# A graph layer and a mixture of experts: the first normalise moved from VectorE to GpSimd, ScalarE's guesses and weight leads moved in its order

## The chip, the cores and the metric

The kernel runs on one core of a Trainium2 chip. The metric is the device time of one execution in microseconds (us), the median of several runs; lower is better. Engines are named as the profile names them: PE is TensorE, DVE is VectorE, ACT is ScalarE, POOL is GpSimd, SP is SyncE, which only issues transfers.

## The reference

The input is x, 16 graphs of 512 nodes by 128 features, and an adjacency matrix of 512x512 for each graph. The first half of the layer is this (the argument x is the layernorm of the input, and layernorm is applied once more inside):

```python
xn = (x - mu) * rsqrt(var + 1e-5) * gamma + beta
s_out, s_in = rsqrt(adj.sum(1)), rsqrt(adj.sum(2))      # 0 where the sum is 0
neighbor = (eye - s_out[:, :, None] * adj * s_in[:, None, :]) @ xn
x = x_in + softplus(xn @ W_self + neighbor @ W_neigh)
```

The second half is a mixture of 8 experts over the 8192 tokens of layernorm(x): logits by a gate, the two best experts with a softmax over their two logits, and for each of the two relu(x W1 + b1) W2 + b2, width 256, weighted and added to x.

## The kernel before

The kernel has two stages. The **graph stage** goes over the 16 graphs in a software pipeline, and the **tile stage** goes over 92 tiles of 128 tokens, sorted by the pair of experts that each token chose.

In the graph stage each engine has its own function `graphs(i, g0, g1, ...)`, which is called for step i with g0 = graph i, g1 = graph i - 1 and so on (`pipeline`, L291). An engine works strictly in the order in which its function lists the work, and engines meet only through semaphores. The steps numbered here as roots are DVE's steps. What matters for one graph g:

- `statistics(g)` (DVE, step g) takes mean and variance of the rows of x_s; `normalise(g)` (DVE, step g + 1, L762) writes u_rows, four tensor_scalar operations of 128x128, and raises u_ready. `turn_u` (PE) transposes u_rows into PSUM, ACT copies it out (`u_out`), and PE projects it. SP waits for u_ready before it loads the x_s of the graph two further on.
- A reciprocal root is a guess on ACT, exp(-0.5 ln v), and one Newton step on DVE. `guess(Root(i, g1, g3, g5))` (ACT, L576) does one pair of activations for three arguments together: the row variances of g1, the degrees of g3, and the variances of the second layernorm of g5. `root(Root(...))` (DVE, L779) is the Newton step, three dependent operations L742 to L744, and writes s_deg (L788) from the degrees.
- ACT's `parts_out` (L613) needs s_deg of the same step, `softplus` gives ln_ready, on which DVE's `first_sum` (L813) waits. `lead_x` (L637) writes the leading half-precision part of the normalised second input, on which DVE's `split` (L901) waits.
- `choose(c)` (DVE, L856) picks the two experts for a group of graphs: 14 dependent small operations. Groups are (0, 1), (2, 3) up to (12, 13), then (14) and (15). So a choice falls into steps 6, 8, up to 18, and into 19 and 20. `weave` issues choose and the other chain (normalise, second_normalise, statistics) alternately.
- `scatter(g)` (POOL, L540) writes the rows of graph g to their sorted places in four indirect transfers; pay has a ring of four graphs. Before it, `count_tokens` writes token numbers.
- `lead_of_weights` (ACT, L653) makes the leading half-precision part of the weights, four pieces for each layer, and `rest_of_weights` (DVE) the remainder, in steps 16, 17, 19 and 20.

The order by hand of ACT in a step before the change is: guess, evacuate(g2, 2), parts_out, evacuate(g2, 3), softplus, sum_rows, (gate_exp where a choice was made), u_out, evacuate(g1, 0), lead_x, evacuate(g1, 1), x1_out, and after steps 8 to 11 a lead of weights of layer 1.

In the tile stage PE turns the rows of a tile, runs the first layer into bank_h and the second into bank_y. ACT writes hh, the leading part of the relu, and DVE `rest_h` (L1065) writes hl, the remainder; DVE also adds the experts' outputs (ya, yo) and copies one expert's weights, L1086. A wait written by `after(...)` shows as line 305. hh and hl have three buffers; `lead_h` on ACT waits for y_made of the tile three back before it writes hh, and `rest_h` waits for the same before it writes hl.

Of the kernel before, what the change touches and what calls it, by code (L numbers as in the profile page):

```python
# [14 lines left out]
P = 128  # L15
EPS = 1e-5

def gnn_moe_kernel(nc, x, adj, gamma, beta, w_self, w_neigh, w_gate, b_gate, bias_gate, w1, b1, w2, b2, out):
# [27 lines left out]
    with ExitStack() as ctx:  # L46
# [301 lines left out]

        QUARTERS = 4
        RESTS = 2 * QUARTERS  # L350
        RESTS_AT = {B: (0, 2), B + 1: (2, 4), B + 3: (4, 6), B + 4: (6, 8)}
        U = 4
        PADS = 2
# [122 lines left out]
        def _(pool):  # L476
# [57 lines left out]
            def count_tokens(g):  # L534

                after(pool, scattered[g.ring], 16 * T * g.lap)
                pool.tensor_tensor(pay[g.ring][:, :, TOKEN].bitcast(I32), pay[g.ring][:, :, TOKEN].bitcast(I32), step4[:],
                                   ALU.add).then_inc(token_ready, 1)
# [9 lines left out]
                        sorted_rows[:, :], bass.IndirectOffsetOnAxis(ap=slot_all[:, g.ring, t:t + 1], axis=0),  # L548
                        pay[g.ring][:, t, :], None).then_inc(scattered[g.ring], 16)

            def graphs(i, g0):
                count_tokens(g0)
                scatter(g0)

            constants()
            pool.wait_ge(pool_c, POOL_ALL)
            pool.wait_ge(dve_c, DVE_PEAK)
            pool.partition_all_reduce(peak_all[:], peak3[:], P, RMAX).then_inc(peak_ready, 1)
            pipeline(B, 1, graphs)

            for n in range(TILES):
                pool.wait_ge(yo_ready, n + 1)
# [5 lines left out]
        def _(act):  # L568
# [74 lines left out]
            def x1_out(g):  # L643
                act.wait_ge(x1_t_made, g.n + 1)
                after(act, logits_made, g.n - 1)
                act.activation(x1_t[g.par][:], bank_x[:], ACT.Copy).then_inc(x1_t_ready, 1)
# [15 lines left out]
            def graphs(i, g0, g1, g2, g3, g4, g5):  # L662

                c5, alone = group_done(g5), i > B
                if i > 0:
                    guess(Root(i, g1, g3, g5))
                if g2:
                    evacuate(g2, 2)
                if g3:
                    parts_out(g3, 0)  # L670
                    parts_out(g3, 1)
                if g2:
                    evacuate(g2, 3)
                if g4:
                    softplus(g4)
                if g1:
                    sum_rows(g1)
                if g5 and alone:
                    lead_x(g5)
                if c5:  # L680
                    gate_exp(c5)
                if g2:
                    u_out(g2)
                if g1:
                    evacuate(g1, 0)
                if g5 and not alone:
                    lead_x(g5)
                if g1:
                    evacuate(g1, 1)
                if g4:  # L690
                    x1_out(g4)

            def between(i):
                if 8 <= i < 8 + QUARTERS:
                    lead_of_weights(i - 8, 1)
                if i in (B + 2, B + 3):
                    for q in range(QUARTERS // 2 * (i - B - 2), QUARTERS // 2 * (i - B - 1)):
                        lead_of_weights(q, 0)
# [32 lines left out]
        def _(dve):  # L731
# [14 lines left out]
            def statistics(g):  # L746
# [8 lines left out]
                for t in range(T):  # L755
# [2 lines left out]
                s.close()  # L758
                dve.tensor_scalar(root_of_rows(g)[:, 0, 0:T], mv[g.par][:, :, 1], 1.0 + EPS, EPS * EPS,
                                  ALU.mult, ALU.add).then_inc(var_ready, 1)  # L760

            def normalise(g):  # L762
                after(dve, u_t_made, g.n - 1)
                dve.wait_ge(root_steps, 3 * (g.n + 1))
                for t in range(T):
                    last = dve.tensor_scalar(u_rows[g.par][:, t, :], x_s[g.par][:, t, :], mv[g.par][:, t, 0:1],
                                             root_of_rows(g)[:, 3, t:t + 1], ALU.subtract, ALU.mult)
                    if t < T - 1:
                        yield
                last.then_inc(u_ready, 1)  # L770

            def degrees(g):

# [172 lines left out]
            def graphs(i, g0, g1, g2, g3, g4, g5, g6):  # L946

                c5, c6, alone = group_done(g5), group_done(g6), i > B + 1
                if g6 and alone:
                    split(g6)  # L950
                weave(g5 and second_norm(g5), c6 and place(c6), c6 and share(c6))
                if g4:
                    combine(g4)
                if g6 and not alone:
                    split(g6)
                if 0 < i < B + 5:
                    root(Root(i, g1, g3, g5))
                if g4:
                    outer(g4)
                if g5:  # L960
                    scale_logits(g5)
                weave(c5 and choose(c5),
                      in_turn(g1 and normalise(g1), g5 and second_normalise(g5), g0 and statistics(g0),
                              i in RESTS_AT and rest_of_weights(*RESTS_AT[i])))
                if g4:
                    first_sum(g4)
                if g2:
                    degrees(g2)
# [95 lines left out]

            def rest_h(g):  # L1065
                dve.wait_ge(hh_ready, g.n + 1)
                after(dve, y_made, g.n - (HS - 1))
                dve.scalar_tensor_tensor(out=hl[g.h][:], in0=bank_h[g.par][:], scalar=0.0, in1=hh[g.h][:],  # L1068
                                         op0=ALU.max, op1=ALU.subtract).then_inc(hl_ready, 1)

# [259 lines left out]
```

## Time and profile before

| | |
|---|---|
| median of 3 runs | 400.36 us (400.26 to 401.82) |
| the profiled execution | 401.21 us, its span 399.1 us |
| busy PE, DVE, ACT, POOL | 329.3, 342.0, 291.4, 171.4 us |
| share of the span | 83%, 86%, 73%, 43% |
| graph stage | to about 225 us |
| tile stage | from about 225 us to the end |

The busy time of an engine is the time in which it runs an instruction; register work, waits and the issuing of DMAs are not in it. All times in the rows are from the start of the span.

### The profile page before, as it was taken

The page shows a single profiled execution, that of the slowest core. Times are in us where ns is not written, and L with a number is a line of the kernel's source. Part 1 is how long each engine was busy: PE and PEld are TensorE (multiplying, and loading weights), DVE is VectorE, ACT ScalarE, POOL GpSimd, SP SyncE. Part 2 cuts the span into 40 slices and gives each one's busy share as a digit, 9 for nine tenths or more (in the row PEclk, how much of TensorE's full clock was granted, in tenths as well). Part 3 has the DMA queues.
Part 4 walks back from the last instruction along what each step waited for, and adds up shares of the span by engine and source line. Part 5 has one row for each costly group of instructions (what it writes and reads, how often), then busy time and mean ns, then how long its engine had stood idle before and what let it go on. Part 6 is the DMA issues. An engine that isn't in the chain of part 4 may idle for free.

```text
span 399.1 us, 13117 instructions
## 1 busy us (share of the span) xinstructions
PE 329.3 (83%) x3995; PEld 303.5 (76%) x3995; DVE 342.0 (86%) x1294; ACT 291.4 (73%) x767; POOL 171.4 (43%) x303
## 2 busy tenths in 40 slices
PE   2696998978988888979951299999999999999970
PEld 1585888878877788867631199999999999999960
DVE  2968999998999999999898669989998989999970
ACT  4497997979899797966431188888888878787830
POOL 8300005344160715335174215555565556565660
PEclk9999999999999999999975579999999999999996
DMA  6895454646474554503021354555555544333200
GB/s 214 295 306 166 147 168 129 225 145 204 166 253 158 203 204 148 167 30 106 15 94 53 104 145 123 162 159 161 154 153 168 159 146 138 89 88 82 58 2 0
DMA packets 51641, 56.74 MB, mean 142 GB/s; under 512 B 6636, under 2 KB 39814, under 8 KB 51601
## 3 DMA queue, kind: packets, MB, share of 16 engines
q1 hardware_dynamic: 44578, 43.41, 35.9%
q0 software_dynamic: 6016, 12.74, 9.0%
q8 instruction: 16, 0.26, 0.3%
q10 hardware_dynamic: 1008, 0.14, 0.2%
q14 instruction: 23, 0.19, 0.2%
HBM read 39.68 MB, written 18.41 MB: 146 GB/s over the span
## 4 chain that ended last, share of the span: by engine, by line
PE 37%; DVE 25%; ACT 15%; issue 12%; DMA 4%; SPq 2%; ACTq 2%; POOL 1%; DVEq 1%; POOLq 0%
PE bank_a L1274 6%; PE bank_a L1275 5%; PE bank_a L1276 5%; ACT unread L595 4%; ACT adj_t L604 3%; DVE pre L799 2%; DVE x L841 2%; PE bank_p L1291 2%; PE bank_p L1290 2%; PE bank_p L1292 2%; PE bank_g L1292 2%; PE bank_g L1291 2%; PE bank_g L1290 2%; PE bank_z L1145 2%; ACT sv L625 2%
## 5 line engine op out<-in xcount | busy, mean ns | idle before, releaser
L563 POOL DMA_INDIRECT out_dram<-yo,rows_in x92 | 90.6, 985 | 76.4 <-issue 45.5
L547 POOL DMA_INDIRECT sorted_rows<-pay_all,slot_all x64 | 64.9, 1014 | 113.0 <-DVE pay_all L897 96.4
L1068 DVE SCALAR_TENSOR_TENSOR hl<-bank_a,hh 128x512 f16<-128x512 f32 x92 | 63.6, 691 | 16.0 <-PE bank_p L1292 4.6
L710 ACT ACTIVATE hh<-bank_a 128x512 f16<-128x512 f32 x92 | 54.9, 597 | 27.5 <-PE bank_a L1276 26.7
L1145 PE MATMUL bank_z<-sv,adj_t 128*128 128x128 f32 x512 | 63.2, 277 | 10.3 <-ACT sv L625 10.3
L1274 PE MATMUL bank_a<-xt,w_two 128*128 128x128 f16 x368 | 68.1, 222 | 2.9 <-ACT xt L704 2.1
L1145 PEld LDWEIGHTS bank_z<-sv,adj_t 128*128 128x128 f32 x512 | 59.5, 192 | 13.4 <-ACT sv L625 12.6
L1275 PE MATMUL bank_a<-xt,w_two 128*128 128x128 f16 x368 | 67.9, 222 | 0.0
L1276 PE MATMUL bank_a<-xt,w_two 128*128 128x128 f16 x368 | 67.9, 222 | 0.0
L715 ACT ACTIVATE w_two<-w_all 128x512 f32 x92 | 58.2, 632 | 9.2 <-DVE table L1060 9.0
L1116 PE MATMUL bank_a<-ident,adj_s 128*128 128x128 f32 x256 | 42.1, 290 | 7.5 <-DMA adj_s<-in_adj_dram 7.5
L1274 PEld LDWEIGHTS bank_a<-xt,w_two 128*128 128x128 f16 x368 | 36.4, 99 | 7.5 <-ACT xt L704 4.9
L1116 PEld LDWEIGHTS bank_a<-ident,adj_s 128*128 128x128 f32 x256 | 32.6, 152 | 10.5 <-POOL pay_all L498 6.3
L1086 DVE COPY w_two<-w_all 128x1024 f16 x92 | 38.9, 423 | 0.8 <-DVE b_all L943 0.7
L595 ACT ACTIVATE unread<-adj_s 128x512 bf16<-128x512 f32 x64 | 39.3, 618 | 0.0
L604 ACT ACTIVATE adj_t<-bank_a 128x512 f32<-128x512 f32 x64 | 38.2, 598 | 0.6 <-PE bank_a L1116 0.2
L1275 PEld LDWEIGHTS bank_a<-xt,w_two 128*128 128x128 f16 x368 | 36.4, 99 | 0.4
L1276 PEld LDWEIGHTS bank_a<-xt,w_two 128*128 128x128 f16 x368 | 36.6, 99 | 0.0
L1290 PE MATMUL bank_p<-w_two,hl 128*128 128x128 f16 x184 | 36.4, 220 | 0.0
L1291 PE MATMUL bank_p<-w_two,hh 128*128 128x128 f16 x184 | 36.3, 220 | 0.0
L1290 PE MATMUL bank_g<-w_two,hl 128*128 128x128 f16 x184 | 36.2, 219 | 0.0
L1291 PE MATMUL bank_g<-w_two,hh 128*128 128x128 f16 x184 | 36.2, 219 | 0.0
(226 smaller groups left out, 967.1 us busy)
## 6 DMA issues: line engine op xcount, KB each, us to landing
adj_s<-in_adj_dram SPq DMA_DIRECT2D x15, 1024.0 KB, 6.0
rows_in<-sorted_rows SPq DMA_DIRECT2D x92, 130.0 KB
x_s<-in_x_dram SPq DMA_DIRECT2D x16, 256.0 KB, 5.9
xr_s<-in_x_dram SPq DMA_DIRECT2D x16, 256.0 KB, 5.9
sorted_rows<-blank_rows SPq DMA_DIRECT2D x29, 130.0 KB
out_dram<-yo,rows_in POOLq DMA_INDIRECT x92
adj_s<-in_adj_dram SPq DMA_DIRECT2D x4, 256.0 KB, 5.5
w1f<-in_L_ffn_W_dram SPq DMA_DIRECT2D x1, 1024.0 KB, 8.4
```

The source lines that it names most:

```text
L547: pool.indirect_dma_start(sorted_rows[:, :], bass.IndirectOffsetOnAxis(ap=slot_all[:, g.ring, t:t + 1], axis=0), pay[g.ring][:, t, :], Non ...
L563: pool.indirect_dma_start(out_rows, bass.IndirectOffsetOnAxis(ap=rows_in[:, n % RING, TOKEN:TOKEN + 1].bitcast(I32), axis=0), yo[n % U][:] ...
L595: last = act.activation(unread[:, t, :], adj_s[g.par][:, t, :], ACT.Copy, accum_out=deg[g.par][:, 0, t:t + 1])
L715: act.activation(words_of(w_two[g.w][:, 1:2]), words_of(w_all[:, bass.ds(second, 1)]), ACT.Copy).then_inc(w_placed_too, 1)
L1068: dve.scalar_tensor_tensor(out=hl[g.h][:], in0=bank_h[g.par][:], scalar=0.0, in1=hh[g.h][:], op0=ALU.max, op1=ALU.subtract).then_inc(hl_re ...
L1116: last = pe.transpose(bank_a[t % 2][:, r * P:(r + 1) * P], adj_s[g.par][:, r, t * P:(t + 1) * P], ident[:])
L1145: last_mm = pe.matmul(bank_z[:, r * P:(r + 1) * P], adj_t[g.par][:, t, r * P:(r + 1) * P], sv[g.par][:, t, :], start=(t == 0 and r == 0), ...
L1274: pe.matmul(o, rest, xt[g.par][:, 0, :], start=True, stop=False)
L1275: pe.matmul(o, lead, xt[g.par][:, 1, :], start=False, stop=False)
L1276: last_mm = pe.matmul(o, lead, xt[g.par][:, 0, :], start=False, stop=True)
L1290: pe.matmul(o, rest, w_lead, start=False, stop=False)
L1291: pe.matmul(o, lead, w_rest, start=False, stop=False)
```

## The change

Four edits. `normalise` moves from DVE to POOL and takes its place there ahead of the scatter of a graph, which now belongs to step g + 7 instead of following only its own waits; the maximum over partitions of the weights' peaks moves between POOL's steps 3 and 4. ACT's guess for step i + 1 is issued in step i: behind x1_out, or, in steps 7, 9, up to 17, where no choice is made, between evacuate(g1, 0) and lead_x. The leads of weights of layer 1 move from the end of steps 8 to 11 into steps 9, 11, 13 and 15, ahead of parts_out. In the tile stage `rest_h` loses its wait for y_made.

```diff
+        LEADS_AT = (9, 11, 13, 15)
@@ gpsimd
-            def graphs(i, g0):
-                count_tokens(g0)
-                scatter(g0)
+            def normalise(g):
+                after(pool, u_t_made, g.n - 1)
+                pool.wait_ge(root_steps, 3 * (g.n + 1))
+                for t in range(T):
+                    last = pool.tensor_scalar(u_rows[g.par][:, t, :], x_s[g.par][:, t, :], mv[g.par][:, t, 0:1],
+                                              root_of_rows(g)[:, 3, t:t + 1], ALU.subtract, ALU.mult)
+                last.then_inc(u_ready, 1)
+
+            def graphs(i, g0, g1, g2, g3, g4, g5, g6, g7):
+                if g1:
+                    normalise(g1)
+                if g7:
+                    count_tokens(g7)
+                    scatter(g7)
+
+            def between(i):
+                if i == 3:
+                    pool.wait_ge(dve_c, DVE_PEAK)
+                    pool.partition_all_reduce(peak_all[:], peak3[:], P, RMAX).then_inc(peak_ready, 1)
-            pool.wait_ge(dve_c, DVE_PEAK)
-            pool.partition_all_reduce(peak_all[:], peak3[:], P, RMAX).then_inc(peak_ready, 1)
-            pipeline(B, 1, graphs)
+            pipeline(B, 8, graphs, between=between)
@@ scalar
-                if i > 0:
-                    guess(Root(i, g1, g3, g5))
                 if g2:
                     evacuate(g2, 2)
+                if i in LEADS_AT:
+                    lead_of_weights(LEADS_AT.index(i), 1)
...
                 if g1:
                     evacuate(g1, 0)
+                early = i > 5 and not c5
+                if early and i < B + 4:
+                    guess(Root(i + 1, g0, g2, g4))
                 if g5 and not alone:
                     lead_x(g5)
                 if g1:
                     evacuate(g1, 1)
                 if g4:
                     x1_out(g4)
+                if not early and i < B + 4:
+                    guess(Root(i + 1, g0, g2, g4))
             def between(i):
-                if 8 <= i < 8 + QUARTERS:
-                    lead_of_weights(i - 8, 1)
@@ vector
-            def normalise(g):
...
-                      in_turn(g1 and normalise(g1), g5 and second_normalise(g5), g0 and statistics(g0),
+                      in_turn(g5 and second_normalise(g5), g0 and statistics(g0),
                               i in RESTS_AT and rest_of_weights(*RESTS_AT[i])))
@@
             def rest_h(g):
                 dve.wait_ge(hh_ready, g.n + 1)
-                after(dve, y_made, g.n - (HS - 1))
```

## Rows read from the trace of the kernel before

**Rows 1.** Windows: stretch, length, busy PE, PEld, DVE, ACT, POOL, clock, DMA, GB/s.
```profile
135.00:155.00 20.00, 18.24 (x167) 17.22 (x167) 18.96 (x95) 17.80 (x55) 6.70 (x9) 1.00 0.60 202
```
**Rows 2.** Waits, 60 to 180 us: total, times, longest.
```profile
DVE roots L742 <- ACT roots L586: 3.6, 5, 1.1
```
**Rows 3.** Timeline of DVE (start, duration, idle before in brackets): roots, steps 12 to 14.
```profile
120.27 0.18 DVE L742 SCALAR_TENSOR_TENSOR roots<-roots 128x16 f32<-128x16 f32 x1 [1.13 <-ACT roots L586]
...
132.75 0.17 DVE L742 SCALAR_TENSOR_TENSOR roots<-roots 128x16 f32<-128x16 f32 x1
...
142.57 0.17 DVE L742 SCALAR_TENSOR_TENSOR roots<-roots 128x16 f32<-128x16 f32 x1 [0.42 <-ACT roots L586]
```
**Rows 4.** Timeline of ACT, step 13 and the start of 14.
```profile
133.65 0.38 ACT L621 ACTIVATE p_s<-bank_p 128x256 f32<-128x256 f32 x1 [1.87 <-issue]
...
136.47 0.63 ACT L635 ACTIVATE soft<-soft 128x512 f32<-128x512 f32 x1
...
140.50 0.62 ACT L641 ACTIVATE pay_all<-x 128x512 f16<-128x512 f32 x1
...
142.07 0.22 ACT L584 ACTIVATE roots<-roots 128x16 f32<-128x16 f32 x1
...
142.44 0.58 ACT L604 ACTIVATE adj_t<-bank_a 128x512 f32<-128x512 f32 x1
```
**Rows 5.** Timeline of DVE, the same stretch.
```profile
134.19 1.10 DVE L766 TENSOR_SCALAR u_rows<-x_s,mv,roots 128x128 f32<-128x128 f32 x4
135.21 1.18 DVE L841 TENSOR_SCALAR x<-pay_all,mv,roots 128x128 f32<-128x128 f32 x4
...
137.73 0.69 DVE L817 TENSOR_TENSOR pay_all<-soft,xo 128x512 f32<-128x512 f32 x1
...
139.78 0.17 DVE L832 TENSOR_SCALAR roots<-mv 128x4 f32<-128x4 f32 x1
...
141.47 0.68 DVE L905 SCALAR_TENSOR_TENSOR pay_all<-x,pay_all 128x512 f16<-128x512 f32 x1
```
**Rows 6.** Timeline of DVE, choose: step 14 woven, step 18 alone.
```profile
144.10 0.22 DVE L866 TENSOR_TENSOR lo<-lo,gate_bias 128x64 f32<-128x64 f32 x1
...
148.96 0.16 DVE L879 TENSOR_TENSOR w<-m 128x8 f32<-128x8 f32 x1
...
190.35 0.23 DVE L872 SCALAR_TENSOR_TENSOR l<-eq,lo 128x64 f32<-128x64 f32 x1
190.61 0.22 DVE L873 TENSOR_REDUCE m<-l 128x8 f32<-128x64 f32 x1
```
**Rows 7.** Timelines of POOL and DVE, 5 to 9 us and 73 us.
```profile
5.65 0.96 POOL L497 MEMSET pay_all<- 128x1040 f32 x1
5.77 0.87 DVE L759 TENSOR_SCALAR roots<-mv 128x4 f32<-128x4 f32 x1
8.29 0.29 POOL L511 TENSOR_SCALAR_AFFINE_SELECT centre<-centre 128x128 f32<-128x128 f32 x1 [0.15 <-POOL upto L510]
...
73.14 0.68 DVE L905 SCALAR_TENSOR_TENSOR pay_all<-x,pay_all 128x512 f16<-128x512 f32 x1
73.36 0.51 POOL L537 TENSOR_TENSOR pay_all<-pay_all,step 128x4 int32<-128x4 int32 x1
```
**Rows 8.** Timeline of DVE, statistics of graph 3.
```profile
27.33 0.88 DVE L751 BATCH_NORM_STATS2 st<-x_s 128x6 f32<-128x128 f32 x4 [3.28 <-DMA x_s<-in_x_dram]
```
**Rows 9.** Timelines of ACT and DVE, steps 17 and 18.
```profile
184.22 0.60 ACT L646 ACTIVATE x_t<-bank_x 128x512 f32<-128x512 f32 x1 [0.81 <-PE bank_x L1154]
185.09 0.24 DVE L832 TENSOR_SCALAR roots<-mv 128x4 f32<-128x4 f32 x1
```
**Rows 10.** Timeline of PE, one tile and the next one's start.
```profile
314.01 0.22 PE L1274 MATMUL bank_a<-xt,w_two 128*128 128x128 f16 x1
...
315.54 0.22 PE L1292 MATMUL bank_p<-w_two,hh 128*128 128x128 f16 x1
315.63 0.22 PE L1274 MATMUL bank_a<-xt,w_two 128*128 128x128 f16 x1
```

More of the change, by code:

```diff
@@ L760, in statistics @@
                                   ALU.mult, ALU.add).then_inc(var_ready, 1)
-            def normalise(g):
[L763 to L770, printed above, removed]
             def degrees(g):
```

## The prediction

> **What bounds the kernel now.** I read the table of windows first, then the waits, then the timelines of DVE and ACT over two steps, with the code beside them. In the 20 us from 135 us, a stretch of the graph stage, DVE is busy 18.96 us, ACT 17.80, PE 18.24 and POOL 6.70 [rows 1]: DVE leads, ACT is close behind, POOL has room. The waits between 60 and 180 us name only one stall of DVE: roots L742 waits for the guess of ACT L586, 3.6 us in 5 cases [rows 2]. The steps of the loop alternate. From an even step's root to the next odd one is 132.75 - 120.27 = 12.48 us (the choice of experts lies in it), from an odd root to the next even one 142.57 - 132.75 = 9.82 us; ahead of the even roots DVE stood idle 1.13 us (in the two pairs in which a lead of weights ran just before) and 0.42 us (in the others) [rows 3]. So DVE's own order sets the end of the even-to-odd stretch, and ACT that of the odd-to-even one. ACT in turn has 1.87 us idle ahead of p_s in an odd step, waiting for the degrees' roots [rows 4].
>
> **Normalise leaves DVE, odd steps.** Four L766 take 1.02 us (134.19 to the start of L841 at 135.21, [rows 5]). That doesn't all come through: first_sum L817, at 137.73, needs the softplus, whose Ln ends at 136.47 + 0.63 = 137.10 [rows 4]. So at most 0.60 us of it reaches L817 and what follows. And then ACT is late: L832 is ready at 139.78 + 0.17 = 139.95 and split L905 starts at 141.47 [rows 5], while ACT's lead_x, which split needs, starts at 140.50 [rows 4].
>
> **The early guess, odd steps.** It goes ahead of lead_x, at 140.50. Its argument was ready at 139.95, so it doesn't wait even if DVE gains nothing. The pair of activations costs some 0.37 us of ACT (L584 starts at 142.07, ACT's next work at 142.44 [rows 4]), so lead_x ends near 140.50 + 0.37 + 0.62 = 141.5, just where split wants it (141.47). DVE's 0.42 us idle goes; split may wait 0.0 to 0.1 us. ACT is now the bound here, and normalise's 1.02 us is spare. I take 0.42 us for each of 5 odd-to-even stretches (roots 8, 10, 12, 14, 16): 2.1 us.
>
> **Leads of weights.** Layer 1's four leads stood behind steps 8 to 11, and two of them lay ahead of a root that waited: 1.13 - 0.42 = 0.71 us [rows 3], 1.4 us in all. Now all four stand in odd steps ahead of parts_out, where ACT idles 1.87 us [rows 4]. After the change about 1.0 us of idle is left there beside the lead, since the root comes earlier; the cover holds. Gain 1.4 us. If the cover failed, it would cost 0.7 us each, four times.
>
> **Normalise leaves DVE, even steps.** There it is woven with choose. L866 at 144.10 to L879 at 148.96 is 4.86 us [rows 6]. Without the four operations the later fillers move up and three more steps of choose run alone. A choose step alone takes 190.61 - 190.35 = 0.26 us [rows 6]. Laying out the chain again: four steps with x (0.40, 0.38, 0.39, 0.59, the last with a first st behind it), three with st (0.33), one with mv (0.40), one with the variance (0.33), then 0.26, 0.26, 0.20: 4.20 us. It gains 0.65 us, not 1.02. ACT's wait for the choice goes with it. Six stretches (roots 7 to 17): 3.9 us, before what POOL takes back.
>
> **What POOL's four operations cost.** The trace has no POOL tensor_scalar of this shape. The nearest row by size is the affine select of 128x128 at 0.29 us [rows 7]; four make 1.2 us. By the code PE turns u_rows only after the last transposes of the next adjacency, most of a 10 us step later, so their length alone costs nothing, nor does their place ahead of the scatters: scatter of graph g now starts after the root of step g + 7, and its ring is wanted in step g + 8. SP's load of the next x_s waits for u_ready, but has two steps.
> But POOL and DVE shut each other out. A DVE tensor_scalar on 128x4 that takes 0.17 us elsewhere (L832, [rows 5]) took 0.87 us at 5.77, beside POOL's memset of 5.65 to 6.61; and POOL's tensor_tensor on 128x4 took 0.51 us at 73.36, until DVE's L905 of 73.14 to 73.82 was over [rows 7]. After a root DVE runs just such operations: xo, x L841, the two-input steps of choose. Bounds for DVE's loss per step: below nothing has no reason; nothing, if POOL's operations slip beside reduces, statistics and PSUM reads; 1.2 us, if POOL's run keeps DVE out throughout. Where one L537 fell beside four L841 they took 1.18 us, the four L766 of the same shape 1.10 [rows 5]: 0.08 for one tiny operation; four longer ones make 0.3 to 0.6. I take 0.45. It leaves 0.2 us per even step, 1.2 us over six; in odd steps the spare 1.02 us absorbs it.
> The Trainium skill (SBUF — State Buffer, "Who interferes with whom") says that the shared ports are an exclusive lock, taken by DVE's 2-port modes, tensor_scalar among them, and by DVE operations with two SBUF inputs against GpSimd's reads. By that rule each of POOL's four is paid in full wherever DVE has no other kind of work: the second rival below. The trace agrees in kind (0.87 for 0.17 us); whether a run of four lets DVE in between it doesn't show.
>
> **The ends of the stage.** First steps: normalise(0) now runs on POOL, just free of its constants; u_ready rises 0.3 to 0.6 us later, SP's queue behind it (x_s, W2, the blank rows, the next x_s) shifts, and DVE waits on that load: 3.28 us idle at 27.33 [rows 8]. Cost 0.5 us. The peak's reduce queues behind normalise(2), long done by then. Steps 2 to 6: ACT-bound, nothing. Step 17: the guess is early too, but its argument comes at 185.09 + 0.24 = 185.33, and x1_out, which began at 184.22, falls behind it, to 185.7 [rows 9]. PE's gate waits for it ahead of the folds and the last product: between nothing and 1.5 us, and since PE has two projections to do first I take 0.4. Steps 18 and 19: the guess goes ahead of the leads; root 20 had a lead (0.7 us) before its guess, gain 0.3 beside the wait for its argument. Together -0.6 us.
>
> **The tile stage.** rest_h loses its wait for y_made. DVE's queue is nearly full there, so a wait less can shorten its tile. But PE is right behind: 27 steps of matmul from 314.01 to 315.54, 0.057 each, and 0.09 us to the next tile at 315.63 [rows 10]. Only 0.035 us a tile can be won, 84 tiles in the loop: 2.9 us at most; nothing, if that gap is PE's own waits; a loss has no reason, as y_made of that tile is implied by hh_ready. I take the middle, 1.5 us.
>
> **Sum.** 2.1 + 1.4 + 1.2 - 0.6 + 1.5 = 5.6 us. The profiled execution took 401.21 us (span 399.1), so it would take 395.6; the median shown is 400.36, 0.85 lower, so 394.8 us. What is about 0.5% (2 us) can't be told from no change.
>
> **Rivals.**
> (1) POOL slips in for free, and PE's gap closes wholly: 2.1 + 1.4 + 3.9 - 0.6 + 2.9 = 9.7 us, 390.7 us. For it: choose has gaps between its dependent steps and many reduces. Against: L841 was slowed even by one tiny POOL operation.
> (2) DVE is kept out for POOL's whole run, 1.2 us: even steps 6 x (0.65 - 1.2) = -3.3; odd steps lose the 0.2 us beyond 1.02, -1.0. Sum 2.1 + 1.4 - 3.3 - 1.0 - 0.6 + 1.5 = 0.1 us: 400.3, no change. For it: at 5.77 DVE got in only at the memset's end.
> (3) Slower: the same place, but POOL's operation with two scalars takes 0.5 us (1.7 times the select's 0.29 [rows 7]), run 2.0 us. Even steps 6 x (0.65 - 2.0) = -8.1; odd steps 5 x -1.0 = -5.0; 3.5 - 13.1 - 0.6 + 1.5 = -8.7: 409.1 us. It decides from a run of about 1.2 us in which DVE is shut out.
> (4) Nothing of the tile stage and 0.65 us wholly eaten: 2.1 + 1.4 - 0.6 = 2.9 us, 397.5; I count it to my forecast.
>
> **Numbers.** Forecast with (4) 0.52, (1) 0.18, (2) 0.17, (3) 0.13. Forecast's own spread 392.5 to 398.5; a tenth of it falls within 0.5%, some of (2) falls to either side. Faster 0.68, same 0.18, slower 0.14. Range 390.5 to 402.
>
> **What would show it.** DVE idle ahead of even roots gone, odd-to-even roots 9.4 us apart in all pairs; even-to-odd 12.3 (11.8 for (1), 13 for (2), 13.8 for (3)); L841 and two-input steps of choose stretched beside POOL's u_rows for the lock; POOL's u_rows near 0.3 us each; split waiting for lead_x; the leads inside ACT's idle ahead of p_s; a tile each 1.59 us. Wrong, if u_ready reaches PE or SP late, if ACT's guess waits for L832 in odd steps, or if tiles keep 1.62 us.

## The result: 1.6% faster, by other sums than predicted

The changed kernel takes 394.06 us (median of 4 runs, 392.50 to 394.80) against 400.63 us of the kernel before in the same series: ratio 0.9835, 95% interval 0.9806 to 0.9864. The forecast was 394.8 us. The profiled execution took 392.50 us with a span of 390.8 us; that of before took 401.21 us with a span of 399.1. So the two profiled executions lie 8.7 us apart and the medians 6.6: the first lies 1.6 us under its median, the second 0.6 us over. The cuts below are of this pair; together they make 8.4 us.

I cut both executions at four events of DVE's timeline, which later serve for every experiment: the root of step 6, the root of step 17, the first and the last hl of the tile stage (92 tiles). A root is the start of its first DVE instruction.

| stretch | before, us | after, us | moved | predicted |
|---|---|---|---|---|
| start to root 6 | 51.91 | 54.96 | +3.05 | +0.5 |
| root 6 to root 17 | 126.15 | 120.68 | -5.47 | -4.7 |
| root 17 to first hl | 53.49 | 53.53 | 0.0 | +0.1 |
| first hl to last hl | 153.03 | 147.03 | -6.00 | -1.5 |

The steps alternate as forecast. Timeline of DVE after the change, steps 13 and 14 (line numbers of the later kernels are shifted: roots is L760 here, split L913, the gate's logits L861, choose L874 to L887):

```profile
131.65 0.17 DVE L760 SCALAR_TENSOR_TENSOR roots<-roots 128x16 f32<-128x16 f32 x1
...
133.06 1.20 DVE L849 TENSOR_SCALAR x<-pay_all,mv,roots 128x128 f32<-128x128 f32 x4
...
140.37 0.69 DVE L913 SCALAR_TENSOR_TENSOR pay_all<-x,pay_all 128x512 f16<-128x512 f32 x1 [0.49 <-ACT pay_all L656]
140.98 0.17 DVE L760 SCALAR_TENSOR_TENSOR roots<-roots 128x16 f32<-128x16 f32 x1
...
142.66 0.19 DVE L861 TENSOR_TENSOR lo<-bank_l,roots 128x32 f32<-128x32 f32 x1 [0.29 <-PE bank_l L1168]
142.89 0.23 DVE L874 TENSOR_TENSOR lo<-lo,gate_bias 128x64 f32<-128x64 f32 x1
...
147.13 0.17 DVE L887 TENSOR_TENSOR w<-m 128x8 f32<-128x8 f32 x1
147.33 0.39 DVE L888 TENSOR_TENSOR pick<-codes,m 128x224 bf16<-128x224 f32 x1
```

The root at 140.98 no longer waits; it comes 9.33 us behind the odd one [rows 3: 9.82]. Choose takes 147.13 - 142.89 = 4.24 us [rows 6: 4.86]; I had laid out 4.20. L849 beside GpSimd's rows takes 1.20 us for four [rows 5: 1.18]. But two new waits stand here: split waits 0.49 us for lead_x, and ahead of choose DVE waits 0.29 us for the gate's product of PE. The waits of DVE from 60 to 180 us; the wait of [rows 2] is gone from the list:

```profile
DVE pay_all L913 <- ACT pay_all L656: 2.4, 5, 0.5
DVE pay_all L825 <- ACT soft L650: 1.5, 5, 0.4
DVE lo L861 <- PE bank_l L1168: 1.3, 5, 0.3
```

ACT, same steps: the lead lies inside the idle time ahead of p_s (1.05 us are left of 1.87, [rows 4]), and the guess at 139.37 doesn't wait:

```profile
130.60 0.87 ACT L674 ACTIVATE w_all<-w2f,scale_f 128x512 f16<-128x512 f32 x1
132.52 0.38 ACT L636 ACTIVATE p_s<-bank_p 128x256 f32<-128x256 f32 x1 [1.05 <-issue]
...
139.37 0.21 ACT L599 ACTIVATE roots<-roots 128x16 f32<-128x16 f32 x1
139.61 0.22 ACT L601 ACTIVATE roots<-roots 128x16 f32<-128x16 f32 x1
139.73 0.61 ACT L656 ACTIVATE pay_all<-x 128x512 f16<-128x512 f32 x1
```

POOL's groups from 60 to 180 us (instructions, busy us, mean ns, idle time ahead of them) show what no row of before could: u_rows takes 947 ns each on average beside DVE, where I had put 0.29 us:

```profile
L548 POOL DMA_INDIRECT sorted_rows<-pay_all,slot_all x45 | 45.6, 1012 | 13.4 <-issue 10.1 <-POOL pay_all L538 3.4
L556 POOL TENSOR_SCALAR u_rows<-x_s,mv,roots 128x128 f32<-128x128 f32 x40 | 37.6, 947 | 19.4 <-PE bank_x L1130 11.4 <-DVE roots L762 7.8
```

And the start. This is the chain that ended last in the changed kernel, between 30 and 50 us ("issue": nothing that the profile shows was waited for):

```profile
29.66 2.20 DVE peak L1004
31.86 1.79 issue
33.66 0.36 POOL peak_all L570
34.01 0.10 POOLq L556 x2
34.11 8.59 issue
42.70 0.86 POOL u_rows L556
...
43.65 2.99 POOL u_rows L556 x3
...
46.66 2.54 DMA x_s<-in_x_dram
...
49.22 0.88 DVE st L769 x4
```

Root 4 starts at 33.39 us and is complete at 33.96, yet normalise(3) starts at 42.70: 8.59 us pass between the all-reduce and GpSimd's next ordinary instruction. SP's load of the next x_s waits for it, and the statistics for that load. The two short entries of GpSimd's queue (POOLq) at 34.01 us, with which this hole begins, are these:

```profile
L556 POOLq MODIFY_POOL_CONFIG  x2: 83/83/83, 34.0 to 34.0; - x2
```

The reduce was followed by such a hole before the change too, behind the same pair of instructions at 31.7 us. The token numbers of graph 0 were queued behind it there, and their scatter starts only at 62 us:

```profile
41.22 0.19 POOL L537 TENSOR_TENSOR pay_all<-pay_all,step 128x4 int32<-128x4 int32 x1 [9.48 <-issue]
```

The hole isn't all of the start. Root 3, which comes before the reduce, already stands at 23.45 us instead of 22.23. The first eight u_rows end at 19.99 us on GpSimd, on VectorE they ended at 18.49, and SP's loads of x_s wait for them.

### The profile page after: what moved, and what is told of

Read it like the earlier page. It is cut to its first block, busy times and chain, and to the rows that moved or that the text cites. A ratio compares the mean times of both kernels' runs of the same rounds, so it can differ in the third digit from the quotient of the medians.

```text
span 390.8 us, 13035 instructions
## 1 busy us (share of the span) xinstructions
PE 324.4 (83%) x3995; PEld 302.2 (77%) x3995; DVE 329.1 (84%) x1230; ACT 291.3 (75%) x767; POOL 230.4 (59%) x367
## 4 chain that ended last, share of the span: by engine, by line
PE 39%; DVE 23%; issue 12%; ACT 9%; POOL 6%; DMA 5%; SPq 3%; ACTq 1%; POOLq 0%; DVEq 0%
PE bank_a L1281 5%; PE bank_a L1283 5%; PE bank_a L1282 5%; DVE x L849 3%; ACT unread L610 3%; PE bank_p L1298 2%; PE bank_p L1297 2%; PE bank_p L1299 2%; DVE pre L807 2%; PE bank_g L1298 2%; PE bank_g L1299 2%; PE bank_g L1297 2%; DMA x_s<-in_x_dram 2%; DVE st L832 2%; POOL u_rows L556 2%
## 5 line engine op out<-in xcount | busy, mean ns | idle before, releaser
L548 POOL DMA_INDIRECT sorted_rows<-pay_all,slot_all x64 | 64.1, 1002 | 34.3 <-issue 15.9
L556 POOL TENSOR_SCALAR u_rows<-x_s,mv,roots 128x128 f32<-128x128 f32 x64 | 58.0, 913 | 38.5 <-DVE roots L762 18.0
L1152 PE MATMUL bank_z<-sv,adj_t 128*128 128x128 f32 x512 | 63.1, 277 | 11.0 <-ACT sv L640 11.0
L1152 PEld LDWEIGHTS bank_z<-sv,adj_t 128*128 128x128 f32 x512 | 59.5, 192 | 13.9 <-ACT sv L640 13.1
L1281 PE MATMUL bank_a<-xt,w_two 128*128 128x128 f16 x368 | 67.3, 221 | 2.1 <-ACT xt L722 1.6
L1283 PE MATMUL bank_a<-xt,w_two 128*128 128x128 f16 x368 | 67.3, 221 | 0.0
L1282 PE MATMUL bank_a<-xt,w_two 128*128 128x128 f16 x368 | 67.2, 221 | 0.0
L1093 DVE COPY w_two<-w_all 128x1024 f16 x92 | 39.8, 433 | 0.8 <-DVE b_all L951 0.7
```

What stands on the lines that cost most here:

```text
L548: pool.indirect_dma_start(sorted_rows[:, :], bass.IndirectOffsetOnAxis(ap=slot_all[:, g.ring, t:t + 1], axis=0), pay[g.ring][:, t, :], Non ...
L556: last = pool.tensor_scalar(u_rows[g.par][:, t, :], x_s[g.par][:, t, :], mv[g.par][:, t, 0:1], root_of_rows(g)[:, 3, t:t + 1], ALU.subtrac ...
L1152: last_mm = pe.matmul(bank_z[:, r * P:(r + 1) * P], adj_t[g.par][:, t, r * P:(r + 1) * P], sv[g.par][:, t, :], start=(t == 0 and r == 0), ...
L1281: pe.matmul(o, rest, xt[g.par][:, 0, :], start=True, stop=False)
L1282: pe.matmul(o, lead, xt[g.par][:, 1, :], start=False, stop=False)
L1283: last_mm = pe.matmul(o, lead, xt[g.par][:, 0, :], start=False, stop=True)
```

## The experiments

Eleven more kernels and one repetition ran, each beside the kernel before (its medians: 400.33 us with the first four, 400.42 with the next four, 399.85 with the next three, 400.06 with the last). All cuts, in us, are from the one profiled execution of each:

| kernel | median | ratio, 95% | root 6 | 6 to 17 | 17 to hl | hl to hl | 
|---|---|---|---|---|---|---|
| e1 wait of rest_h gone | 395.24 | 0.9884 (0.986-0.9909) | 51.43 | 126.13 | 53.76 | 147.38 |
| e2 rows on GpSimd alone | 401.24 | 1.0035 (1.0017-1.0054) | 55.22 | 123.11 | 53.17 | 152.70 |
| e3 ScalarE's edits alone | 398.81 | 0.9973 (0.9953-0.9993) | 50.55 | 124.35 | 54.22 | 153.45 |
| e4 reduce behind step 4 | 401.25 | 1.0021 (1.0001-1.0041) | 59.23 | 120.72 | 53.75 | 147.17 |
| a0 changed kernel again | 394.47 | 0.9835 (0.9799-0.9871) | 55.22 | 120.70 | 55.24 | 148.29 |
| e8 VectorE's rows 0 to 3 | 388.26 | 0.9712 (0.9685-0.9739) | 50.62 | 120.63 | 53.57 | 146.60 |
| e9 guess behind lead_x | 390.49 | 0.9761 (0.9732-0.9789) | 51.15 | 122.62 | 52.63 | 148.35 |
| e10 more on GpSimd | 398.19 | 0.9961 (0.9934-0.9988) | 55.24 | 125.03 | 58.32 | 146.96 |
| e7 another wait instead | 400.37 | 1.001 (0.999-1.0031) | 50.66 | 126.13 | 53.30 | 152.13 |
| e5 early guess alone | 399.96 | 0.9989 (0.9968-1.001) | 51.50 | 124.33 | 55.54 | 153.42 |
| e6 leads alone | 399.64 | 0.998 (0.9965-0.9996) | 51.07 | 124.70 | 55.51 | 152.52 |
| e11 two more edits | 388.39 | 0.9703 (0.968-0.9725) | 51.37 | 120.61 | 52.71 | 147.47 |

Three of these executions lie far from the median of their kernel, so their cuts don't stand for it: that of e4 took 397.16 us, the fastest of twelve, that of e10 401.84, the slowest of twelve, and that of e5 401.41 us.

**e1: the wait alone.** The kernel before with

```
             def rest_h(g):
                 dve.wait_ge(hh_ready, g.n + 1)
-                after(dve, y_made, g.n - (HS - 1))
```

> The kernel before with one edit: rest_h no longer waits for y_made. Theory A (the prediction as recorded: the gap between tiles on PE is all that can be won, 0.035 us a tile): 1.5 us faster, 2.9 at most; the graph stage unchanged. Theory B (the two traces: last hl less first hl shrank from 153.0 to 147.0 us, and 20 us of the tile stage hold 348 matmuls for 335): the missing wait alone is worth 5 to 6 us, as it also removes stalls of PE at the turns of the loop; time near 395, ratio 0.985 to 0.988. Theory C (those 6 us come from something else, as the code's other place or the clock after the graph stage): less than 1 us.

It is worth 4.6 us by the ratio, 5.65 by the cut hl to hl, with the graph stage unchanged: theory B, if a little under its 5 to 6 us. Where it comes from, the groups of DVE's hl between 260 and 360 us show (idle time ahead of them and what ended it), first of before, then of e1:

```profile
L1068 DVE SCALAR_TENSOR_TENSOR hl<-bank_a,hh 128x512 f16<-128x512 f32 x60 | 41.5, 691 | 8.6 <-PE bank_p L1292 3.7 <-PE bank_g L1292 1.1
```
```profile
L1067 DVE SCALAR_TENSOR_TENSOR hl<-bank_a,hh 128x512 f16<-128x512 f32 x62 | 42.8, 690 | 5.2 <-ACT hh L710 3.5 <-issue 0.3
```

62 tiles instead of 60 fit in 100 us. The median from hl to hl was 1.63 us and is 1.57. DVE, not PE, set the pace before: between 240 and 368 us hh lay ready 0.41 us before hl started (median), and hl started 0.08 us behind the end of yo, in e1 0.02 us. And PE stood more often than my one pair of tiles [rows 10] showed: between 240 and 368 us the starts of two matmuls lay 0.15 us or more apart 24 times before (7.5 us in all) and 9 times in e1 (3.6 us).

**e7: another wait in its place.** Did DVE wait for y_made, or did the wait itself cost?

```
-                after(dve, y_made, g.n - (HS - 1))
+                dve.wait_ge(xt_ready, 1)
```

> The kernel before with rest_h's wait for y_made replaced by a wait for xt_ready >= 1, which holds long before. Theory W (the wait itself costs time on VectorE's queue, whatever it waits for, since its condition always held): as slow as before, ratio 0.998 to 1.002, hl to hl 1.63 us. Theory Y (VectorE did wait for y_made, or the sum in a register that the wait needed cost the time): as fast as without it, ratio about 0.988, hl to hl 1.57.

As slow as before: theory W. By DVE's own order the condition of the wait that was dropped always held (first_expert had waited for a later y_made one tile earlier), so what cost time is one more wait on the queue ahead of hl. From the start of yo to that of hl, e7 and then the changed kernel:

```profile
291.35 0.34 DVE L1081 SCALAR_TENSOR_TENSOR yo<-bank_p,rows_in,ya 128x128 f32<-128x128 f32 x1
291.77 0.69 DVE L1068 SCALAR_TENSOR_TENSOR hl<-bank_a,hh 128x512 f16<-128x512 f32 x1
292.38 0.34 DVE L1074 SCALAR_TENSOR_TENSOR ya<-bank_g,rows_in 128x128 f32<-128x128 f32 x1
```
```profile
304.50 0.35 DVE L1088 SCALAR_TENSOR_TENSOR yo<-bank_p,rows_in,ya 128x128 f32<-128x128 f32 x1
304.87 0.69 DVE L1075 SCALAR_TENSOR_TENSOR hl<-bank_a,hh 128x512 f16<-128x512 f32 x1
305.48 0.34 DVE L1081 SCALAR_TENSOR_TENSOR ya<-bank_g,rows_in 128x128 f32<-128x128 f32 x1
```

0.42 against 0.37 us here. The median between 240 and 368 us is 0.43 us in e7 and in the kernel before, 0.37 in the changed kernel and 0.36 in e1: 0.06 us. The other three intervals of DVE's tile (hl to ya, ya to w_two, w_two to yo) have the same medians in all of them.

**e2: normalise on GpSimd alone.** The diff is the part of the change that moves normalise (with the reduce behind step 3); ACT's order and rest_h's wait are those of before.

```
-                      in_turn(g1 and normalise(g1), g5 and second_normalise(g5), ...
+                      in_turn(g5 and second_normalise(g5), ...
...
+            def graphs(i, g0, ..., g7):
+                if g1:
+                    normalise(g1)
```

> The kernel before with normalise alone moved to GpSimd (and the peak's reduce behind step 3): guesses, leads and rest_h as before. Theory A (recorded: 1.2 us from the even steps less 0.5 at the start): 0.7 us faster. Theory B (start costs 3.0 us by root 6, seen at the roots of the changed kernel; each choice is 0.6 us shorter, six times 0.6 = 3.7, as DVE is hardly kept out): 0.7 us faster too, but made of -3.7 and +3.0: roots 6 to 17 should shrink by 3 to 4 us against the kernel before, and root 6 come 3 us late. Theory C (lock: DVE pays 0.45 us a step): roots 6 to 17 shrink by 1.2 us only, and the kernel comes out 2 us slower than before.

0.35% slower, where both A and B had it 0.7 us faster. The cuts are near those of theory B: root 6 to 17 gains 3.0 us, the start loses 3.3. Its waits of DVE, 60 to 180 us, say why 3.0 and not more: part of what DVE wins it waits away for the guess (5.0 us instead of 3.6, [rows 2]).

```profile
DVE roots L757 <- ACT roots L601: 5.0, 5, 1.4
DVE pay_all L822 <- ACT soft L650: 1.6, 5, 0.4
```

**e3, e5, e6: ScalarE's edits.** On the kernel before; e3 has both parts, e5 the first, e6 the second.

```
-                if i > 0:
-                    guess(Root(i, g1, g3, g5))
...
+                early = i > 5 and not c5
+                if early and i < B + 4:
+                    guess(Root(i + 1, g0, g2, g4))
...
+                if not early and i < B + 4:
+                    guess(Root(i + 1, g0, g2, g4))
```
```
+                if i in LEADS_AT:
+                    lead_of_weights(LEADS_AT.index(i), 1)
...
-                if 8 <= i < 8 + QUARTERS:
-                    lead_of_weights(i - 8, 1)
```

> The kernel before with ScalarE's edits alone: early guess, and leads behind the choice in steps 9, 11, 13, 15. normalise stays on DVE. Theory A (recorded terms 2.1 + 1.4 - 0.1): 3.4 us faster, odd-to-even roots 9.4 us apart. Theory B (choice starts when TensorE's gate is there, and the gate hangs on x1_out behind the guess, not on the root): leads 1.4 us, guess 0.1 us a pair, less 0.7 us at step 18: 1 to 2 us faster; the even roots come 0.4 us earlier but the wait for the gate ahead of the first choose step grows by as much.

> The kernel before with the early guess alone. Theory A (recorded: 0.42 us for each of 5 odd-to-even stretches, less 0.4 in step 17): 1.7 us faster. Theory B (the even roots come 0.4 us earlier, but choose waits as much longer for TensorE's gate): under 0.5 us either way, choice to choice 22.3 us as before.

> The kernel before with layer 1's leads moved to steps 9, 11, 13 and 15, behind the choice. Both theories: the two roots that waited 1.13 us wait 0.42, 1.4 us faster (ratio 0.9965), choice to choice 22.3 us in all steps instead of 23.0 in two. If the choice is bound by the gate and not by the root, the two long periods shrink all the same, since the lead stood ahead of x1_out's queue too.

From the first step of choose to that of the next choice (five gaps from 53 to 166 us; before 22.33, 23.01, 23.01, 22.30, 22.31 us): e6 has 22.34, 22.31, 22.29, 22.30, 22.31; e5 22.26, 22.24, 22.22, 22.22, 22.23; e3 22.26, 22.23, 22.22, 22.24, 22.23. So the early guess is worth 0.08 us a pair beside the two collisions, and the leads nothing once the guess is early: it is queued ahead of the lead then, wherever the lead stands. My 2.1 and 1.4 us counted one thing twice: root 6 to 17 gains 1.8 us in e3, 1.8 in e5 and 1.45 in e6. Where the 0.42 us went, the wait of DVE in e5 says, with the roots' own wait gone:

```profile
DVE lo L856 <- PE bank_l L1164: 1.5, 5, 0.3
```

As an addition to the kernel before, e3 gains 1.1 us by the ratio (predicted 3.4), e6 0.8; e5 can't be told from no change. Its executions fall into two groups, 398.2 to 399.1 us with a granted clock of 0.947 to 0.952 over the span, and from 400.8 us up with 0.930 to 0.936, so its median weighs the clock more than the edit (see a0). e3 loses 0.8 us between roots 18 and 19 (12.95 instead of 12.17 us), the price of x1_out behind the guess in step 17 that I had put at 0.4.

**e4: the reduce behind step 4.** The changed kernel with

```
-                if i == 3:
+                if i == 4:
```

> The changed kernel with the peak's all-reduce on GpSimd behind step 4 instead of step 3. In the changed kernel GpSimd stands idle 8.67 us between that reduce (33.66) and the next normalise (42.70), though root 4 was there at 33.8. Theory B (after the reduce GpSimd reloads its code, some 8.7 us, and normalise(3) sits behind that; behind step 4 the same idle time lies where the next normalise is not yet due or is late by less): root 6 2 us earlier, time 1 to 2.3 us below the changed kernel. Theory A (recorded: the reduce costs nothing where it is): no change. Theory D (the reload only moves, and hits normalise(4) as it hit normalise(3)): no change or 1 us worse, the 8.7 us idle ahead of the next u_rows again.

None of the theories: about 7 us slower than the changed kernel by the medians, and D's loss of 1 us is far too small. Its profiled execution shows 4.3 of the 7, all by root 6 (59.23 instead of 54.96). It is the fastest one and has the highest clock (0.935 over the span; the others go down to 0.916), so the rest lies in executions that no profile shows. The chain that ended last shows a hole ahead of the reduce too:

```profile
34.19 3.60 POOL u_rows L556 x4
...
37.80 0.01 POOLq L570
37.82 6.05 issue
43.87 0.39 POOL peak_all L570
44.27 0.02 issue
44.29 0.15 DVE peak_c L1009
```

GpSimd stands still twice: 6.05 us before the all-reduce, and 8.6 us (7.07 here) behind it, before an ordinary instruction. A pair of MODIFY_POOL_CONFIG opens each hole, here at 37.8 and at 44.2 us. In the changed kernel the first hole began at 27.3 us and ran mostly while GpSimd waited for the peak (1.79 us of it show in the chain); behind step 4 DVE waits for it, 5.65 us idle ahead of L1009. The Trainium skill (GPSIMD Engine Reference, "2.1 Instruction dispatch") gives about 6 us for the first call of freshly loaded code, with no instruction to see. The 6.05 us agree. That the longer hole on the way back is a swap of code too is inferred from the pair of instructions at its start; no run shows what GpSimd does in it.

**e8: VectorE keeps rows 0 to 3.**

```
-                if g1:
+                if g1 and g1.n >= 4:
                     normalise(g1)
...
+                      in_turn(g1 and g1.n < 4 and normalise(g1), g5 and second_normalise(g5), ...
```

> The changed kernel, but VectorE normalises graphs 0 to 3 as before and GpSimd only graphs 4 to 15; the reduce stays behind step 3. Theory B (GpSimd swaps its code for the reduce and back, idle 6.3 us before and 8.7 us behind it, and normalise(3) sat behind that; its u_rows of graphs 0 and 1 cost 0.8 us more): root 6 back at 51.9 instead of 55.0, the rest as in the changed kernel: 3 us faster than it, about 391. Theory A (the start costs 0.5): 0.5 us faster. Theory F (the start is bound elsewhere, by loads): no change.

388.26 us, the fastest kernel of the study and 6.2 us below a0, which ran beside it. Root 6 is back at 50.62, the rest is unchanged. POOL's timeline: the reduce comes at 29.95 us, and root 5, for which the next u_rows wait, only 11 us later, so that the hole behind it costs nobody anything. The hole ahead of the reduce has gone the same way: its MODIFY_POOL_CONFIG stand at 13.6 us.

```profile
29.95 0.39 POOL L570 PARTITION_ALL_REDUCE peak_all<-peak  x1 [16.36 <-DVE peak L1014]
41.61 3.77 POOL L556 TENSOR_SCALAR u_rows<-x_s,mv,roots 128x128 f32<-128x128 f32 x4 [11.28 <-DVE roots L762]
```

Over all profiles root 6 stands at 51.1 us on average where VectorE has rows 0 to 3 (nine, 50.55 to 51.91), and at 55.2 where GpSimd has them and the reduce behind step 3 (four, 54.96 to 55.24): the start costs 4.0 us, eight times my term. 1.3 of them are there at root 3, before the reduce (23.56 instead of 22.23 us on average), and 2.2 come between roots 5 and 6 (11.95 instead of 9.79 us), where the hole lies. e8 takes both away at once; no run takes away one alone.

**a0: the changed kernel again.**

> The changed kernel once more, unedited, beside the others. Theory B, as the runs of single parts add up: wait of rest_h -4.6, rows on GpSimd +1.4, ScalarE's edits -1.1 make -4.3 us; so about 394 to 396 us, ratio 0.984 to 0.990. Theory E (the start is a toss: the long idle of TensorE behind the reduce lowers its granted clock in some runs, as it did in the kernel with the reduce behind step 4, where 40 to 60 us had 0.83): the spread of the times is wide, 392 to 397, and a profile with a granted clock under 1.00 in 20 to 60 us has root 6 later than 54.96.

The same ratio, 0.9835. The single edits measured alone made 4.3 us (theory B), the whole makes 6.6; the cut root 6 to 17 shows 0.6 of what they gain by being together, the rest isn't located. The spread is 390.96 to 395.74 us, that of e8 387.71 to 389.42. Theory E's reason for it doesn't hold: the granted clock of this profile was 0.79, 0.87 and 0.83 in the three windows of 10 us from 10 to 40 us, where the first profile had 1.00, and root 6 is only 0.26 us later (55.22). Its profile also has a stretch that the first one lacks: PE's granted clock is at its lower level, 1.2 GHz, from 190 to 193 us, while PE was busy without a break, with the folds of the weights and then the product L1152, which takes 5.47 us for 3.84; so root 18 to 19 takes 14.59 us for 12.89. Windows of PE (busy, instructions, clock, DMA, GB/s):

```profile
188.00:190.00 2.00, 2.00 (x7) 0.96 0.00 0
190.00:192.00 2.00, 2.00 (x12) 0.50 0.03 8
```

e5 shows the same 14.59, e6 13.81, e10 17.56; so their "17 to hl" is not their edits' alone (in e10 the lower level lasts from about 192 to 201 us). The rest of e8's gain over its cut of the start goes with such stretches, though no profile splits it: the executions of a0 with a clock of 0.945 or more over the span took 390.96 to 393.86 us, the others (0.927 to 0.936) 395.08 to 395.74, and all of e8's had 0.949 or more. What decides when the stretches come was not settled.

**e9: the guess behind lead_x** (on e8; and no early guess in step 17).

```
-                early = i > 5 and not c5
-                if early and i < B + 4:
-                    guess(Root(i + 1, g0, g2, g4))
+                early = 5 < i <= B and not c5
                 if g5 and not alone:
                     lead_x(g5)
+                if early:
+                    guess(Root(i + 1, g0, g2, g4))
```

> The kernel with VectorE's rows 0 to 3, and the early guess behind lead_x instead of ahead of it, and no early guess in step 17. Theory B (choose starts when the gate of TensorE is there, so split's wait for lead_x of 0.4 to 0.5 us in odd steps costs nothing): steps 6 to 16 unchanged within 0.5 us, choice to choice 21.6 us; step 17 gives back 0.5. Theory S (split's wait is on the path): 5 times 0.4, 2 us faster than with the guess ahead.

Slower than e8 by 2.2 us, which neither theory had. Step 17's part came (root 18 to 19: 12.12 us). Its waits of DVE, 60 to 180 us:

```profile
DVE lo L871 <- PE bank_l L1178: 3.2, 5, 0.6
DVE pay_all L835 <- ACT soft L650: 1.5, 5, 0.4
DVE pay_all L923 <- ACT pay_all L656: 0.2, 1, 0.2
```

Split's wait is gone (2.3 us in e8), the wait for the gate grew by nearly as much (from 1.4): the way to the choice is bound by PE, from odd root to choice 11.24 us (e8 11.25). So theory B was right there. The loss, 0.43 us from choice to choice (22.03 instead of 21.60), is nearly all inside choose. From its first step to the start of L888 (pick, the operation behind the last step; its line number differs from kernel to kernel): before 5.04 us, changed kernel and e8 4.44, e2 4.57, e9 4.78. Its first steps are longer, beside GpSimd's four u_rows that run from 117.41 to 120.60 and are themselves short (0.80 us each, 0.95 in e8):

```profile
118.29 0.42 DVE L884 TENSOR_TENSOR lo<-lo,gate_bias 128x64 f32<-128x64 f32 x1
118.63 0.43 DVE L859 TENSOR_SCALAR x<-pay_all,mv,roots 128x128 f32<-128x128 f32 x1
118.89 0.20 DVE L885 TENSOR_REDUCE m<-lo 128x8 f32<-128x64 f32 x1
119.02 0.47 DVE L859 TENSOR_SCALAR x<-pay_all,mv,roots 128x128 f32<-128x128 f32 x1
```

So the two engines do hold each other up, and who pays differs. The four u_rows start 0.87 us ahead of choose in e9 as in e8. What differs is VectorE's xo before it (L827): in e9 it has ended when they start, in e8 it runs beside the first one for 0.34 us, and there GpSimd's operations are the stretched ones (1.01, 0.86, 1.15, 0.83 us; e9 0.80, 0.79, 0.78, 0.84). That this start decides who gives way is inferred; no run moves it alone.

**e10: two more rows on GpSimd** (on the changed kernel).

```
                 last.then_inc(u_ready, 1)
+                if g.n >= 5:
+                    after(pool, spare_made, g.n - 5)
+                    for t in range(2):
+                        last = pool.tensor_scalar(spare[:, t, :], ident[:], shift_c[:, 0:1], shift_c[:, 1:2],
+                                                  ALU.subtract, ALU.mult)
+                    last.then_inc(spare_made, 1)
```

> The changed kernel with two more tensor_scalar of 128x128 with two scalars per partition on GpSimd behind u_rows of each graph from 5 on, into a tile that nobody reads. Theory A (each such operation shuts VectorE out, 0.45 us for four): the choose chain L874 to L887 grows from 4.24 by 0.2 us, 1.2 to 2.4 us in all. Theory B (VectorE loses under 0.1 us a step to four): no more than 0.5 us slower as long as GpSimd's scatters, 1.6 us later, hold up nobody; the added ones take 0.8 us each.

3.7 us slower than a0, more than either theory had. Choose grows by 0.16 to 0.73 us a time (4.60 to 5.17 us to L888's counterpart, 5.83 for 5.20 in the last). But of the 4.4 us that root 6 to 17 grows over the changed kernel in this profile, 2.5 lie in two odd-to-even stretches (11.20 and 9.91 us for 9.33), where DVE waits for GpSimd's scatters. So it doesn't measure the lock alone. Groups of POOL and one wait of DVE, 60 to 180 us:

```profile
L564 POOL TENSOR_SCALAR spare<-ident,shift_c 128x128 f32<-128x128 f32 x22 | 18.6, 853 | 0.0
```
```profile
DVE pay_all L833 <- DMA sorted_rows<-pay_all,slot_all: 4.6, 3, 2.8
```

**e11: e8 with no early guess in step 17, and a second redundant wait gone.**

```
-                early = i > 5 and not c5
+                early = 5 < i <= B and not c5
...
             def place_weights(g, first):
-                after(dve, y_made, g.n - (WS - 1))
```

> The kernel with VectorE's rows 0 to 3 (388.3 us, ratio 0.971), and two edits more: no early guess in step 17, and VectorE's place_weights loses its wait for y_made too, which always held as well. Step 17: root 18 to root 19 back from 12.9 to 12.1 us, 0.7 us faster. Tile stage: Theory P (VectorE was the bound before, TensorE is now: 27 matmuls in 1.585 us with gaps of 2.8 us in all between 240 and 368 us) nothing in the steady tiles, under 1 us at the turns of the loop; hl to hl 1.57 to 1.59. Theory W (each wait on VectorE's queue always costs 0.06 us): 5 us more, hl to hl 1.53. So P says about 387.5 us, W about 382.

The time is theory P's: hl to hl stays (147.47 us), and theory W's 5 us don't come. It isn't the proof of P's reason, though: from ya to w_two, the instruction that lost the wait, the median is 0.258 us with it in the kernel before and in e8, and 0.258 without it in e11. So this wait took nothing at its own place, not even before, when VectorE set the pace. Step 17 gives its 0.8 us (root 18 to 19: 12.12), but the median doesn't tell it from e8.

## Why the prediction was right

The time was right by 0.7 us, and the cut root 6 to 17 within 0.8 (5.5 against 4.7). That the whole came out so near is luck: two large errors cancelled, the start (-3.5 us against my sum) and the tile stage (+4.0). Two of my own signs of being wrong were there: u_ready reaches SP late in the first steps, and u_rows take 0.95 us each, not 0.3.

- **Early guess 2.1, leads 1.4.** Together 1.8 (e3, root 6 to 17). The stall went as said, odd-to-even roots are 9.33 apart (predicted 9.4). What I missed: the even root is not what starts the choice, the gate's product on PE is, and it waited within 0.3 us behind; and an early guess by itself takes the root out of the lead's way.
- **Normalise out of choose, 1.2 after the lock.** The 0.66 us were about right, the lock's 0.45 wrong: by my layout of the chain, to L888's counterpart 5.04 - 0.66 = 4.38 us would be free of it, so it took 0.06 in the changed kernel, 0.19 in e2, 0.40 in e9. Rival (1)'s reason held in the changed kernel. Even-to-odd roots are 12.26 us apart, as I said (12.3), but for another reason: the choice is 0.60 us shorter and starts 0.38 us later behind its root (1.91 us instead of 1.53), as it waits for the gate. The Trainium skill (SBUF — State Buffer, "Who interferes with whom") lets the loser block for the whole instruction of the other. In kind e9's first steps agree (0.42 for 0.23 us), in size the measurement says otherwise: four u_rows of 0.9 us beside choose cost 0.06 us in the changed kernel.
- **They pay more together.** Root 6 to 17 gains 3.0 us by the rows (e2) and 1.8 by ScalarE (e3), and 5.5 by both: with the rows off VectorE the guess is late, with the guess early VectorE is full. I had added them as if independent, with a ceiling in odd steps, and came to 4.7.
- **GpSimd's four operations, 1.2 us long.** 3.7 us, three times as long. Rival (3) alone had them longer (2.0 us) and came to 409 us; it fell with its assumption that VectorE stands out of the whole run. Length alone cost nothing in the middle, as said, but little room is left (e10). In the first steps it did cost: 1.3 us by root 3, where I had 0.5 for the whole start.
- **The start, 0.5.** 4.0 us. Beside the 1.3 us of the slow rows, the step that failed was "the peak's reduce queues behind normalise(2), long done by then": I asked what the reduce waits for, and not what waits behind it. The hole was there to read in the trace of before, as 9.48 us of idle time ahead of POOL's first tensor_tensor, hidden because nothing needed GpSimd then.
- **Steps 17 to 20, 0.1.** 0.0: step 18 lost 0.72 (predicted 0.4), root 20 gained 0.68 (predicted 0.3).
- **The tile stage, 1.5, at most 2.9.** 5.5 us (mean of six profiles with a wait 152.9, of eight without 147.4). The mechanism was right and the bound wrong: one pair of tiles with PE packed stood for all 84, where windows would have shown the stalls (335 matmuls from 280 to 300 us; the changed kernel has 348 there).

## What to carry to other kernels

Before an engine gets new work behind a library call such as an all-reduce, look at its idle time after that call: work that now queues there waits until the hole is over. A wait whose condition always holds isn't free everywhere: on the engine that sets the pace, as a second wait ahead of a short instruction, it cost 0.06 us a tile (e7); at another place of the same queue it cost nothing (e11). And a stall is worth what stands behind it: take the next releaser of the same stretch (here PE's gate) before multiplying the idle time by its count, and take a stage's slack from a window over many tiles, not from one.

## What the runs showed of the hardware

- GpSimd's tensor_scalar of 128x128 f32 with two scalars per partition takes 0.78 us at the least and up to 1.35 beside VectorE; VectorE's own of that shape (L849) takes 0.33 to 0.44 in the changed kernel.
- Around a partition_all_reduce GpSimd stands still, each time behind a pair of MODIFY_POOL_CONFIG: 6.05 us before it in e4 and 6.34 in the changed kernel, and 7.07 (e4) to 9.48 us (kernel before) after it.
- One wait more ahead of VectorE's hl costs 0.06 us though its condition always holds (e7 against e1); one less ahead of w_two gains nothing (e11).
- Four GpSimd tensor_scalar beside VectorE's choose cost VectorE 0.06 us in the changed kernel and 0.40 in e9, which moved 0.4 us of work on a third engine; in e9 GpSimd's own are the short ones.
- PE's granted clock fell to 1.2 GHz for some 3 us (in e10 some 9) while PE was busy without a break with fp32 work, in some executions and not in others of the same kernel: the product L1152 took 5.47 us for 3.84.
